# A mixture-of-experts down product contracted as 128 and 48 rows, five products for six

**Profile.** One profiled execution on the slowest core, in us unless ns is written; L12 is line 12 of the kernel. 1 busy time (PEld: TensorE's weight loads), 2 busy tenths in 40 slices (PEclk: granted clock), 3 DMA queues, 4 the chain that ended last, 5 costly groups with the idle time before them and its releaser, 6 DMA issues.

```text
span 1117.5 us, 20788 instructions
## 1 busy us (share of the span) xinstructions
PE 940.1 (84%) x5544; PEld 815.5 (73%) x5545; DVE 680.4 (61%) x1621; ACT 484.3 (43%) x1023; POOL 609.6 (55%) x480
## 2 busy tenths in 40 slices
PE   3189989989989989989989977459999999999940
PEld 3068868778877777877876865448989989989930
DVE  4764965965956956956857747844545545445423
ACT  3445434435335336326326313445555555555520
POOL 4043338548448448358457462816666666667640
PEclk9599989989989989989989997869999999999975
DMA  7200002102102102102101124857777777767769
GB/s 296 81 1 20 10 30 85 46 10 84 56 5 79 56 11 75 55 18 85 38 26 59 38 86 149 263 166 121 124 121 120 121 119 122 126 113 127 116 125 369
DMA packets 73297, 104.82 MB, mean 94 GB/s; under 512 B 8336, under 2 KB 61712, under 8 KB 72752
## 3 DMA queue, kind: packets, MB, share of 16 engines
q0 software_dynamic: 26928, 37.90, 18.7%
q1 hardware_dynamic: 45184, 62.31, 17.8%
q10 hardware_dynamic: 1152, 4.19, 0.9%
HBM read 49.05 MB, written 55.31 MB: 93 GB/s over the span
## 4 chain that ended last, share of the span: by engine, by line
PE 33%; issue 28%; POOL 23%; DVE 7%; DMA 5%; ACT 2%; SPq 1%; POOLq 0%; DVEq 0%; ACTq 0%
PE ring L470 20%; POOL hid_lo L1297 9%; PE scr L470 9%; POOL listed L1352 8%; POOL res L1345 4%; DMA part<-sum_b 2%; PE ring L640 2%; PE ring L620 2%; DMA eraw<-w_down 1%; DMA sum_b<-ysb,put_now 1%; DVE eh L1239 1%; DVE xt_lo L1217 1%; DVE ht_lo L1247 1%; ACT eg L844 1%; DVE wlo L1013 1%
## 5 line engine op out<-in xcount | busy, mean ns | idle before, releaser
L1297 POOL TENSOR_TENSOR hid_lo<-hid,hid_hi 128x512 fp32r<-128x512 f32 x112 | 160.2, 1438 | 205.2 <-ACT hid_hi L712 204.8
L1364 POOL DMA_INDIRECT sum_a<-ysb,put_now x72 | 111.8, 1552 | 88.2 <-DMA sum_a<-ysb,put_now 49.7
L1239 DVE SCALAR_TENSOR_TENSOR eh<-eg,xg,ring 128x176 f32<-128x176 f32 x144 | 57.3, 398 | 157.0 <-ACT eg L844 156.9
L470 PE MATMUL ring<-y_hi,whi 128*128 128x512 f32 x256 | 108.9, 425 | 50.5 <-DVE hid L936 25.8
L1352 POOL DMA_INDIRECT listed<-xrow,slot_u x128 | 129.9, 1015 | 37.1 <-issue 37.1
L1364 POOL DMA_INDIRECT sum_b<-ysb,put_now x72 | 111.7, 1552 | 39.8 <-DMA sum_b<-ysb,put_now 19.4
L470 PE MATMUL ring<-feat_hi,whi 128*128 128x512 f32 x288 | 117.5, 408 | 17.3 <-DVE hid L936 14.8
L470 PE MATMUL ring<-whi,hid_hi 128*128 128x256 f32 x448 | 127.6, 285 | 1.4 <-POOL hid_lo L1297 1.4
L470 PE MATMUL ring<-wlo,hid_hi 128*128 128x256 f32 x448 | 126.7, 283 | 0.0
L470 PE MATMUL ring<-whi,hid_lo 128*128 128x256 f32 x448 | 126.7, 283 | 0.0
L719 ACT ACTIVATE gate<-ring 128x512 f32<-128x512 f32 x112 | 66.2, 597 | 125.4 <-PE ring L470 125.4
(11 more groups left out here) (203 smaller groups left out, 2384.3 us busy)
## 6 DMA issues: line engine op xcount, KB each, us to landing
xg<-listed SPq DMA_DIRECT2D x144, 144.0 KB, 2.9
eraw<-w_up SPq DMA_DIRECT2D x16, 352.0 KB, 6.9
xin<-x SPq DMA_DIRECT2D x8, 512.0 KB, 3.5
sum_b<-padrow SPq DMA_DIRECT2D x8, 512.0 KB, 3.8
sum_a<-x SPq DMA_DIRECT2D x8, 512.0 KB, 3.0
part<-sum_a SPq DMA_DIRECT2D x8, 512.0 KB, 12.2
part<-sum_b SPq DMA_DIRECT2D x8, 512.0 KB, 13.8
out<-part ACTq DMA_DIRECT2D x8, 512.0 KB, 6.9
```

Of the source, the lines that this page charges most:

```text
L470: mm = pe.matmul(out, lhs[a], rhs[b], start=first and n == 0, stop=last and n == 2)
L1239: V.scalar_tensor_tensor(eh[:, b, :], eg[:, b, :], xg[:, odd * GROUP + j, bass.ds(expert + WCOL, 1)], ring[:, 1, b, EI:2 * EI], ALU.mult, ...
L1297: G.tensor_tensor(hid_lo[:, f, :], hid[:, silu.events[turn.kind].index(event) % 2, :], hid_hi[:, f, :].bitcast(F32), ALU.subtract).then_in ...
L1364: G.indirect_dma_start(out=sums[j % SUMS], out_offset=bass.IndirectOffsetOnAxis(ap=put_now[:, at:at + 1], axis=0), in_=ysb[:, j, :], in_of ...
```

**Timings so far.**

| what | value |
|---|---|
| time, median of 3 runs | 1114.1 us (1113.87 to 1121.95) |
| profiled execution, its own time | 1119.61 us |
| its span | 1117.5 us |
| granted TensorE clock, whole span / 860 to 1000 us | 0.93 / 1.00 |
| busy share of the span: TensorE, VectorE, ScalarE, GpSimd | 84%, 61%, 43%, 55% |
| 700 to 740 us (end of the dense part, weights loading): TensorE busy, DMA share, rate | 14.14 us of 40, 0.82, 264 GB/s |
| 860 to 1000 us (experts): TensorE busy, VectorE, ScalarE, GpSimd | 136.55 us of 140, 69.66, 75.23, 94.47 |
| loads of expert up weights: count, size, median from issue to landing | 16, 352 KB, 6.9 us |

**Reference program.**

```python
B, S, H = (4, 128, 256)
E, K, I, SI = (16, 4, 176, 704)
...
def step(acc, ew):
    w_gu, w_d, cw = ew
    h = _silu_mul(x @ w_gu.T, I)               # I = 176 inner columns
    return (acc + h @ w_d.T * cw[:, None], None)
acc0 = jnp.zeros_like(x)
sparse, _ = jax.lax.scan(step, acc0, (expert_gate_up, expert_down, combine.T))
return (shared + sparse).reshape(orig_shape)
```

**Patch.** The 176 inner rows are contracted as 128 and 48. The first 128 take three products as before. The other 48 are laid twice into one operand, at rows 0 to 47 and 64 to 111: the first copy is the high part, the second the low rest. One product of 112 rows then gives high by high and low by high together, and one of 48 rows gives high by low: five matmuls a tile. For this VectorE writes `eh` with two instructions and `ht_lo` with two, and the down weights get the same layout. It is built in memory early in the run by seven DMAs (`weight_rows`) into `w_rows`, which also holds the up weights, so each expert's weights come in one load of 128 x 1216 elements instead of one of 128 x 704 and one of 96 x 512; ScalarE and VectorE split them with one instruction each.

```diff
+REST = EI - P
+TWICE = P // 2 + REST
...
-        ht_hi = sb("ht_hi", [EHP, 2, D], F32R, moe)
-        ht_lo = sb("ht_lo", [EHP, 2, D], F32R, moe)
+        ht_hi = sb("ht_hi", [P, 2, D], F32R, moe)
+        ht_lo = sb("ht_lo", [P, 2, P], F32R, moe)
...
-                    sp.dma_start(eraw[e][:, 0:EU], w_up[e, :, :]).then_inc(w_in[e], 16)
-                    sp.dma_start(eraw[e][0:EHP, EU:EW], w_down[e, :, :]).then_inc(w_in[e], 16)
+                    sp.dma_start(eraw[e][:, :], w_rows[e, :, :]).then_inc(w_in[e], 16)
+
+            def weight_rows():
+
+                one, two, low = slice(EU, EU + D), slice(EU + D, EW), P - EH
+                sp.dma_start(w_rows[:, :, 0:EU], w_up[:, :, :]).then_inc(rows_out, 16)
+                sp.dma_start(w_rows[:, 0:EH, one], w_down[:, 0:EH, 0:D]).then_inc(rows_out, 16)
+                sp.dma_start(w_rows[:, EH:P, one], w_down[:, 0:low, D:2 * D]).then_inc(rows_out, 16)
+                for p0 in (0, P // 2):
+                    sp.dma_start(w_rows[:, p0:p0 + REST, two], w_down[:, low:EH, D:2 * D]).then_inc(rows_out, 16)
+                    sp.dma_start(w_rows[:, p0 + REST:p0 + P // 2, two].rearrange("e p d -> p e d"),
+                                 padrow[0:P // 2 - REST, 0:D].unsqueeze(1).to_broadcast([P // 2 - REST, E, D])
+                                 ).then_inc(rows_out, 16)
...
                 if turn.kind == "first":
                     sp.dma_start(sum_a[TOKENS:TOKENS + P, :], padrow[:, 0:D]).then_inc(zero_out, 16)
+                    weight_rows()
...
-                for k in range(2):
-                    mm = pe.transpose(ring[0:EH, 2, b, k * P:(k + 1) * P], eh[:, b, k * EH:(k + 1) * EH], ident[:, :])
+                pe.transpose(ring[:, 2, b, 0:P], eh[:, b, 0:P], ident[:, :])
+                mm = pe.transpose(ring[0:TWICE, 2, b, P:2 * P], eh[:, b, P:P + TWICE], ident[:, :])
...
-                for k in range(2):
-                    lhs = (ht_hi[:, b, k * P:(k + 1) * P], ht_lo[:, b, k * P:(k + 1) * P])
-                    to = bass.ds(at + EU + k * D, D)
-                    mm = three(scr[:, b, 0:D], lhs, (ew_hi[0:EHP, to], ew_lo[0:EHP, to]), k == 0, k == 1)
+                to = bass.ds(at + EU, D)
+                three(scr[:, b, 0:D], (ht_hi[:, b, 0:P], ht_lo[:, b, :]), (ew_hi[:, to], ew_lo[:, to]), True, False)
+
+                to = bass.ds(at + EU + D, D)
+                pe.matmul(scr[:, b, 0:D], ht_hi[0:TWICE, b, P:2 * P], ew_hi[0:TWICE, to], start=False, stop=False)
+                mm = pe.matmul(scr[:, b, 0:D], ht_hi[0:REST, b, P:2 * P], ew_lo[0:REST, to], start=False, stop=True)
...
-                        V.scalar_tensor_tensor(eh[:, b, :], eg[:, b, :], xg[:, odd * GROUP + j, bass.ds(expert + WCOL, 1)],
-                                               ring[:, 1, b, EI:2 * EI], ALU.mult, ALU.mult).then_inc(h_done[j], 1)
+                        share = xg[:, odd * GROUP + j, bass.ds(expert + WCOL, 1)]
+                        V.scalar_tensor_tensor(eh[:, b, 0:P], eg[:, b, 0:P], share, ring[:, 1, b, EI:EI + P], ALU.mult, ALU.mult)
+
+                        twice = [P, 2, REST]
+                        V.scalar_tensor_tensor(eh[:, b, P:2 * P].rearrange("p (c n) -> p c n", c=2)[:, :, 0:REST],
+                                               eg[:, b, P:EI].unsqueeze(1).to_broadcast(twice), share,
+                                               ring[:, 1, b, EI + P:2 * EI].unsqueeze(1).to_broadcast(twice),
+                                               ALU.mult, ALU.mult).then_inc(h_done[j], 1)
...
-                        V.tensor_tensor(ht_lo[0:EH, b, :], ring[0:EH, 2, b, 0:D], ht_hi[0:EH, b, :].bitcast(F32), ALU.subtract
+                        V.tensor_tensor(ht_lo[:, b, :], ring[:, 2, b, 0:P], ht_hi[:, b, 0:P].bitcast(F32), ALU.subtract)
+
+                        again = ht_hi[P // 2:TWICE, b, P:2 * P]
+                        V.tensor_tensor(again, ring[P // 2:TWICE, 2, b, P:2 * P], again.bitcast(F32), ALU.subtract
                                         ).then_inc(ht_lo_done[j], 1)
```

More of the change, by code:

```diff
@@ L140, in build @@
 def build(nc, x, w1, w_up, w_down, out, xn2_rows, acc, ids, picked):
+    w_rows = nc.dram_tensor("w_rows", (E, P, EW), F32, kind="Internal").ap()
     listed = nc.dram_tensor("listed", (LISTED, XW), F32, kind="Internal").ap()
@@ L243, in build @@
         xt_lo = sb("xt_lo", [P, GROUP, D], F32R, moe)
-        ht_hi = sb("ht_hi", [EHP, 2, D], F32R, moe)
-        ht_lo = sb("ht_lo", [EHP, 2, D], F32R, moe)
+        ht_hi = sb("ht_hi", [P, 2, D], F32R, moe)
+        ht_lo = sb("ht_lo", [P, 2, P], F32R, moe)
         eg = sb("eg", [P, 2, EI], F32, moe)
-        eh = sb("eh", [P, 2, EI], F32, moe)
+        eh = sb("eh", [P, 2, 2 * P], F32, moe)
         ysb = sb("ysb", [P, GROUP, D], F32, moe)
@@ L293, in build @@
         pad_out = sem("pad_out")
+        rows_out = sem("rows_out")
         id_out = sem("id_out")
@@ L410, in turn_ @@
                 if turn.kind == "last":
+                    sp.wait_ge(rows_out, 16 * 7)
                     sp.wait_ge(*pair_done.before(turn, "W1"))
@@ L658, in _ @@
             pe.wait_ge(w_lo, E)
-            pe.wait_ge(pad_rows, 2)
+            pe.wait_ge(pad_rows, 1)
             def experts_of(g):
@@ L699, in upper_expert @@
             def upper_expert(e):
[L700 to L703, removed]
+                act.wait_ge(w_in[e], 16)
+                nc.scalar.copy(ew_hi[:, e * EW:(e + 1) * EW], eraw[e][:, :]).then_inc(w_hi, 1)
             def hidden(turn, events, extra=None):
@@ L851, in group @@
                             act.wait_ge(*free)
-                        nc.scalar.copy(ht_hi[0:EH, b, :], ring[0:EH, 2, b, 0:D]).then_inc(ht_hi_done[j], 1)
+                        nc.scalar.copy(ht_hi[:, b, :], ring[:, 2, b, 0:D]).then_inc(ht_hi_done[j], 1)
                     elif what == "down":
@@ L1017, in lower_expert @@
                 dve.wait_ge(w_hi, e + 1)
[L1018 to L1021, removed]
+                a, b = e * EW, (e + 1) * EW
+                V.tensor_tensor(ew_lo[:, a:b], eraw[e][:, :], ew_hi[:, a:b].bitcast(F32), ALU.subtract).then_inc(w_lo, 1)
             dve.wait_ge(consts, 1)
@@ L1376, in _ @@
             pool.wait_ge(zero_out, 16 * (CHUNKS + 1))
-            G.memset(ht_hi[64:EHP, :, :].bitcast(F32), 0.0).then_inc(pad_rows, 1)
-            G.memset(ht_lo[64:EHP, :, :].bitcast(F32), 0.0).then_inc(pad_rows, 1)
+            G.memset(eh[:, :, EI:P + P // 2], 0.0).then_inc(pad_rows, 1)
             groups(pool, group)
```

**Predicted.** It took TensorE, with VectorE level with it, to bound the expert stage: each group gains 0.36 us and pays some 0.3, saving 2 us over 36 groups; larger loads cost 2 us. Sum about zero: 1113 us, 1102 to 1123.

**After the run.** Change in run time: +4.2%.

The changed kernel takes 1162.0 us (median of 4 runs, 1158.7 to 1168.8) against 1114.0 us: 4.2% slower, ratio 1.042 with a 95% interval of 1.037 to 1.048. The execution profiled took 1158.66 us, with a span of 1156.9 us.

The account below looks back on a forecast made before the run.

Parts of the forecast that it names:

- The step that failed: Expert stage, TensorE: one down product of six goes, saving 0.12 us a tile, 0.48 us a group, 17 us in all.
- The chain through VectorE: From tile 3's up product to the last two down products: eh 0.12 to 0.26 us longer, ht_lo 0.07 to 0.15, 0.3 together.
- strongest way to slower: Later eh also delays transposes of tiles 0 and 1 and first down product: 0.3 us a group more, 1126 us; slower 0.22.
- the product that runs beside VectorE's chain: In each group, the down product hidden beside VectorE's chain saves nothing, so the gain is 3 x 0.12 = 0.36 us.
- The 2 us for larger expert loads: Outside the groups: 64 KB more an expert, eight loaded after the last shared product, 0.5 MB at 264 GB/s, 2 us more.
- The copies that build the rows: Copies building the weight rows run beside the first turn, whose transfers are light; priced at nothing.
- The cap by GpSimd's scatters: Expert stage: scatters waited for fresh tiles only 6.8 us in 140 us, capping the gain at about 16 us.

**Why the prediction was wrong.**

The prediction was 1113 us, 1102 to 1123, no change; the changed kernel took 1162 us.

**The main cause.** Each tile's last down product contracts 48 rows between products of 112 and 128 rows, and neither its weight load nor that of the product behind it runs ahead: it starts 0.22 us after the one ahead of it and the next one starts 0.31 us later, where 0.12 us is the distance among tall products. With the same product widened to 112 rows, mostly by rows that it didn't need, the time fell from 1162.0 to 1129.5 us and the expert stage from 373.4 to 338.5 us: 34.9 us of the 47.4 us lost. The kernel before with the last of its six products cut to 48 rows, which leaves out the rest of that one correction and changes nothing else, lost 35.1 us in the same stretch. Either way the price, net of the waiting that it hides, is 0.24 us a tile.

**The step that failed** was the first: one product of six goes, so TensorE's work falls by 0.12 us a tile. It took the distance between equal products as the price of every product, whatever its rows. Going to five products with a short one added work: the five take 0.98 us where the six take 0.72 us once they run on end. Where 17 us were to be saved, this term cost 26.8 us over the stage: 34.9 us for the short product less the 8.1 us that five tall ones gain.

The trace shows the mechanism as far as it goes: the weight load of the 48-row product and that of the product behind it start together with their products, instead of about one product ahead. With 64 rows in place of 48 the stage took 373.5 us against 373.4 us, so the price is the same; products of 96, 112 and 128 rows follow each other without it.

The dense part of the kernel before speaks for a price at the change of height, and not in a low product itself. There four transposes of 32 rows stand between tall products (start us, us, what):

```profile
113.56 0.39 PE L470 MATMUL ring<-feat_lo,whi 128*128 128x512 f32 x1
113.78 0.39 PE L470 MATMUL ring<-feat_hi,wlo 128*128 128x512 f32 x1
114.10 0.43 PE L574 MATMUL scr<-ident,lgt 32*128 32x32 f32 x4
114.46 0.50 PE L470 MATMUL ring<-feat_hi,whi 128*128 128x512 f32 x1
114.80 0.40 PE L470 MATMUL ring<-feat_lo,whi 128*128 128x512 f32 x1
```

The first low one starts 0.32 us after the tall one ahead of it, and the second tall one behind them 0.34 us after the first, where the tall ones there are otherwise 0.22 to 0.24 us apart. The four low ones follow each other by 0.06 to 0.08 us, and the tall one behind them comes after 0.15 us. It is the same in seven of the eight places of this kind; in the eighth TensorE waited for ScalarE. It isn't that they are transposes: those of 128 rows in the expert stage start 0.16 us after the up product ahead of them, the distance of up products among themselves. No run has low down products one behind the other, so for these it stays a reading.

The Trainium skill, on its page "TensorEngine Tiling (Array Packing)", sections "Tiling Modes" and "Key Properties", lists layouts of the array with 128, 64 and 32 rows, and says: "Changing tiling mode (not just tile) drains the TensorE". The runs and this trace agree with that rule if products of 32, 48 and 64 rows take another layout than those of 96 to 128. That the array changes its layout is the page's account; the traces have only the distances and the late loads.

**The chain through VectorE** was read rightly in place and nearly in size, but not as a whole. `eh` grew from 0.40 to 0.58 us (0.35 and 0.23), within the forecast; `ht_lo` from 0.34 to 0.50 us (0.20 and 0.30), just over; the stretch from the end of the fourth up product to the third down product from 1.74 to 2.10 us, 0.36 us where 0.3 us was said. The prediction priced it as just eating the gain. It named as its strongest way to slower that a later `eh` would also hold up the transposes of tiles 0 and 1, with 0.3 us of slack against it. That did happen: with only VectorE's split in the kernel before, the transposes waited 5.5 us for `eh` in 140 us, in 23 places, and the stage took 340.7 us, 14.7 us more. In the kernel with 112 rows in the last product the waits of the transposes for `eh` and of the down products for their low rest were together 12.3 us in 140 us, against 1.5 us in the kernel before. With VectorE's work put back to that of the kernel before, which leaves out the low-by-high part of the 48 rows, the stage of that kernel fell from 338.5 to 317.9 us and its time from 1129.5 to 1109.2 us. So VectorE's part was mis-sized by nearly half: 20.6 us among five tall products, where 11 us were priced.

Splitting `eh` was dear because an instruction's time does not shrink with its columns: with 176 columns it took 398 ns, and its parts with 128 and 96 columns took 348 and 308 ns, so 27% more columns cost 65% more time. The Trainium skill, "VectorE: DVE Perf Modes", section "The TRN2 errata", says that VectorE operations with a source in SBUF run slower than specified by a fixed cost per instruction. The rows agree that a part of the time is fixed; they don't show whether it is that cost.

**What the fewer products are worth.** Five tall products with VectorE's work unchanged gain 8.1 us of the stage (326.0 to 317.9 us); in time 1109.2 us against 1116.5 us, ratio 0.994 (0.991 to 0.997). The prediction had 17 us on TensorE, and 13 us without the product that runs beside VectorE's chain. The distances from each down product to the next, added up over the stage, did fall by 15.3 us, from 101.9 to 86.6 us. But 7.5 us came back in the steps into and out of the down products and between the two transposes of `eh`; what holds TensorE up at each of them no run isolates. With VectorE's longer work, which the full change needs, even the kernel with 112 rows in its last product stays 1.4% above the kernel before.

The 47.4 us by which the stage grew are thus 34.9 us for the short product and 20.6 us for VectorE, less 8.1 us. The three are steps of one chain of kernels, so they add up by construction, and their sizes depend on the order: among six products VectorE's split cost 14.7 us.

**Smaller steps.** The 2 us for larger expert loads didn't show. They would stand between the last product of the shared expert and the first up product: this gap was 28.4 to 29.2 us in the three profiled kernels with two loads an expert and 27.3 to 27.8 us in the four with one. The copies that build the rows show no cost either: outside the stage the four kernels that have them spent 783.5 to 792.6 us, the three others 790.4 to 792.3 us. The cap by GpSimd's scatters was not reached: in 140 us of the changed kernel's stage they waited 30.2 us for fresh tiles, against 6.8 us before.

**What to carry to other kernels.**

Count TensorE's products by the distance between their starts, and only among products of like height: one of 48 or 64 rows among tall ones cost 0.24 us more than one of 112 rows here, so pad it, with zeros or with rows that do no harm; 112 rows among products of 128 were enough. Before an instruction is split on an engine that is busy half the time, look whether it stands in a chain that another engine ends on: here VectorE was busy 161 us of the stage's 326, and 0.34 us more a tile still cost 15 us with six products and 21 us with five.

**What the runs showed of the hardware.**

- A product of 48 or 64 rows between products of 96 to 128 rows starts 0.21 to 0.22 us after its predecessor and its successor 0.31 us after it, at a granted clock of 1.00; products of 112 and 128 rows mix at 0.11 to 0.12 us, and those of 96 rows follow each other at 0.12 us.
- Four transposes of 32 rows between tall products start 0.06 to 0.08 us apart, but the first of them 0.32 us after a tall product where 0.22 us is usual, and the second tall one behind them again 0.34 us after the first.
- The price is partly hidden where TensorE would have waited anyway: 0.10 + 0.19 us of added distance a tile, or 42 us over 144 tiles, and more where a product follows at once, came out as 35 us both ways. In the kernel before with one 48-row product a tile, the steps from a transpose into the down products, where TensorE waits for VectorE, shrank from 19.2 to 7.9 us over the stage.
- VectorE's `eh` as two instructions of 128 and 96 columns takes 656 ns (348 and 308 ns), as one of 176 columns 398 ns.
